# Attention in a fused transformer step: the row maximum's last reduction on GpSimd instead of VectorE

**Profiler page.** The page is one execution under the profiler, slowest core; times in us unless marked ns, Lnnn a source line. Parts: engine busy times, 40 slices in busy tenths (PEclk is TensorE's granted clock), DMA queues, the critical chain, the costliest instruction groups (busy, mean ns, idle before and its releaser), DMA issues. The chain is left out here.

```text
span 739.9 us, 18689 instructions
## 1 busy us (share of the span) xinstructions
PE 684.6 (93%) x7868; PEld 271.1 (37%) x7868; DVE 679.5 (92%) x815; ACT 638.5 (86%) x1171; POOL 158.3 (21%) x231
## 2 busy tenths in 40 slices
PE   3658999999999999999999999999999999998875
PEld 3534333333333333333333333333333333345654
DVE  6969999999999999999999999999999999875485
ACT  5657999999999999999999999999999999955345
POOL 6296562030003000300030003000300030121331
PEclk9988999999999999999999999999999999999998
DMA  4000000000000000000000000000000000000001
GB/s 124 8 2 15 16 16 16 15 16 16 16 16 16 16 16 17 16 16 16 16 16 16 17 16 16 16 16 16 16 16 15 16 16 9 8 2 1 1 0 58
DMA packets 41027, 12.81 MB, mean 17 GB/s; under 512 B 36464, under 2 KB 40688, under 8 KB 40944
## 3 DMA queue, kind: packets, MB, share of 16 engines
q1 hardware_dynamic: 40944, 11.62, 7.0%
HBM read 2.29 MB, written 1.05 MB: 5 GB/s over the span
## 5 line engine op out<-in xcount | busy, mean ns | idle before, releaser
L1219 DVE TENSOR_REDUCE mpart<-ps 128x2 f32<-128x1024 f32 x512 | 583.6, 1217 | 13.7 <-PE ps L813 13.7
L619 ACT ACTIVATE kn_raw<-ps 128x512 f32<-128x512 f32 x1024 | 554.2, 595 | 29.9 <-PE ps L878 10.5
L828 PE MATMUL ps<-kn_raw,vt 128*32 128x256 f32 x4096 | 327.6, 392 | 2.1 <-ACT kn_raw L608 2.0
L878 PE MATMUL ps<-qb,kb 64*128 64x256 bf16 x2048 | 203.6, 275 | 2.9 <-ACT kb L552 1.4
L813 PE MATMUL ps<-kb,qa 64*128 64x512 bf16 x1024 | 198.4, 385 | 4.8 <-DVE mpart L1219 3.7
L878 PEld LDWEIGHTS ps<-qb,kb 64*128 64x128 bf16 x2048 | 59.8, 94 | 215.3 <-ACT kn_raw L619 191.9
L828 PEld LDWEIGHTS ps<-kn_raw,vt 128*32 128x32 f32 x4096 | 80.9, 108 | 132.9 <-issue 72.6
L453 POOL CAST qn_raw<-negm 128x8 bf16<-128x8 f32 x32 | 7.0, 219 | 340.8 <-DVE negm L1231 340.8
L813 PEld LDWEIGHTS ps<-kb,qa 64*128 64x128 bf16 x1024 | 49.8, 93 | 52.1 <-DVE mpart L1219 10.7
L473 POOL TENSOR_TENSOR rsum<-first_raw,negone 128x32 f32<-128x32 f32 x7 | 38.0, 5433 | 98.5 <-ACT first_raw L599 98.5
L552 ACT ACTIVATE kb<-ps 128x1024 bf16<-128x1024 bf16 x16 | 15.9, 1022 | 11.8 <-PE ps L763 11.5
(11 more groups left out here) (119 smaller groups left out, 327.7 us busy)
## 6 DMA issues: line engine op xcount, KB each, us to landing
x<-x_dram SPq DMA_DIRECT2D x4, 256.0 KB, 6.0
qb<-qn_raw SPq DMA_TRANSPOSE x64, 2.4
out_dram<-x SPq DMA_DIRECT2D x4, 256.0 KB, 2.3
qa<-qn_raw SPq DMA_TRANSPOSE x62, 2.4
w<-w_dram SPq DMA_DIRECT2D x1, 641.0 KB, 7.4
w<-w_dram SPq DMA_DIRECT2D x1, 384.0 KB, 5.4
kc<-k_dram SPq DMA_DIRECT2D x1, 192.0 KB, 3.2
```

The lines of the kernel that those rows point to most:

```text
L619: act.activation(probs[:, j % PROBS, :], ps[:, bank(key), :], ACT.Exp, scale=SCALE).then_inc(ring_used, 1)
L828: last = pe.matmul(ps[32 * h:32 * h + 32, B_OUT, cols], vt[:, 2 * s + half, HQ * quad_of(n) + h, :], probs[:, j % PROBS, half * QW:(half + ...
L878: last = pe.matmul(ps[:, bank(key), half * QW:(half + 1) * QW], kb[rows, 2 * quad_of(n) + h // 2, tile * P:(tile + 1) * P], qb[rows, n % 2 ...
L1219: dve.tensor_reduce(mpart[:, n % 2, t, 2 * pr:2 * pr + 2, j], ps[:, B_PAIR + 2 * pr:B_PAIR + 2 * pr + 2, :], AX.X, ALU.max).then_inc(pair_ ...
```

**Old kernel.**

| | before |
|---|---|
| median of 3 runs | 742.36 us |
| profiled execution, its own time | 741.65 us |
| its span | 739.9 us |
| PE busy | 684.6 us (93%), 7868 instructions |
| DVE busy | 679.5 us (92%), 815 instructions |
| ACT busy | 638.5 us (86%), 1171 instructions |
| POOL (GpSimd) busy | 158.3 us (21%), 231 instructions |
| mean granted TensorE clock | 0.983 of full speed |
| DVE pair maxima L1219, 512 times | 583.6 us busy, 1217 ns each |
| ACT exponentials L619, 1024 times | 554.2 us busy, 595 ns each |

**Task.**

```python
x = x + attn_a(layernorm(x))      # softmax attention, 2048 tokens, 16 heads of 8 channels
x = x + ffn(layernorm(x))
x = x + attn_b(layernorm(x))      # linear attention
x = x + ffn(layernorm(x))
# attn_a, with q and k rotated:
attn = jnp.einsum('bhnd,bhmd->bhnm', q, k) * scale
attn = jax.nn.softmax(attn, axis=-1)
out = jnp.einsum('bhnm,bhmd->bhnd', attn, v)
```

**Change tried.** VectorE keeps the pair maxima only. GpSimd waits for a unit's sixteen pair maxima and takes the largest of the four partial maxima in two rounds, each as a + max(b - a, 0): a subtraction, a maximum with zero and an addition, each waiting for the one before. It then writes the negated maximum to `negm` and, in bf16, to the slot, and the remainder as before. VectorE waits, before it writes a buffer of `mpart` again, until GpSimd has finished with it.

```diff
+            def larger(to, a, b, over):
+                link(pool.tensor_tensor(over, b, a, ALU.subtract))
+                link(pool.tensor_scalar(over, over, 0.0, None, ALU.max))
+                link(pool.tensor_tensor(to, a, over, ALU.add))
             def put_max(n):                                   # on GpSimd
                 q = quad_of(n)
-                pool.wait_ge(neg_s, n + 1)
+                m = mpart[:, n % 2]
+                pool.wait_ge(pair_used, 2 * (n + 1) * STEPS)
+                larger(mhalf[:, :, :, :], m[:, :, :, 0:2], m[:, :, :, 2:4], excess[:, :, :, :])
+                larger(rowmax[:, :, :], mhalf[:, :, :, 0], mhalf[:, :, :, 1], excess[:, :, :, 0])
                 tiles = slice(first_tile(n), first_tile(n) + UT)
                 slot = qn[:, tiles, HQ * q:HQ * q + HQ, S_MAX]
-                link(pool.tensor_copy(slot, negm[:, n % 2]))
-                pool.tensor_tensor(qn[:, tiles, HQ * q:HQ * q + HQ, S_MAX + 1], negm[:, n % 2], slot,
+                pool.tensor_scalar(negm[:, :, :], rowmax[:, :, :], -1.0, None, ALU.mult)
+                link(pool.tensor_scalar(slot, rowmax[:, :, :], -1.0, None, ALU.mult))
+                pool.tensor_tensor(qn[:, tiles, HQ * q:HQ * q + HQ, S_MAX + 1], negm[:, :, :], slot,
                                    ALU.subtract).then_inc(max_s, 1)
             def take_max(g):                                  # on VectorE
                 n, s = divmod(g, STEPS)
                 j, t = divmod(s, UT)
+                if s == 0 and n >= 2:
+                    dve.wait_ge(max_s, n - 1)
                 for pr in range(2):
                     ...
-                if s == STEPS - 1:
-                    put_max(n)
-            def put_max(n):                                   # on VectorE
-                dve.wait_ge(pair_used, 2 * (n + 1) * STEPS)
-                if n >= 2:
-                    dve.wait_ge(max_s, n - 1)
-                dve.tensor_reduce(negm[:, n % 2], mpart[:, n % 2], AX.X, ALU.max, negate=True).then_inc(neg_s, 1)
```

More of the change, by code:

```diff
@@ L175, in build @@
         mpart = sb("mpart", [P, 2, UT, HQ, CHUNKS], F32)
-        negm = sb("negm", [P, 2, UT, HQ], F32)
+        mhalf = sb("mhalf", [P, UT, HQ, 2], F32)
+        excess = sb("excess", [P, UT, HQ, 2], F32)
+        rowmax = sb("rowmax", [P, UT, HQ], F32)
+        negm = sb("negm", [P, UT, HQ], F32)
         rsum = sb("rsum", [P, TPC, HQ, 2], F32)
@@ L263, in build @@
         pair_used = sem("pair_used")
-        neg_s = sem("max_reduced")
         max_s = sem("max_ready")
```

**Effect.** Run time went up by 1.9%.

The changed kernel takes 757.66 us (median of four runs, 752.99 to 759.62) beside 742.09 us of the kernel before: 1.0189 times as long (95% interval 1.0163 to 1.0216), slower by 15.6 us. In a later comparison it took 755.04 us (six runs, 751.44 to 756.98) beside 742.44 us, 1.0167 times (1.0142 to 1.0192).

The account below looks back on a forecast made before the run. VectorE was taken to set the pace in the attention units. From 742.4 us, 6.4 us came off for the removed reduction and 11 us were added for seven stalls, giving 747 us, between 739 and 753 us.

Parts of the forecast that it names:

- what the removal is worth: VectorE's small reduction costs 0.22 us per unit in line; removing it over roughly 29 VectorE-paced units gains 6.4 us.
- the chain and the wait: GpSimd's put_max grows 2.0 us; after scale_sums slack is a few tenths of a microsecond, so TensorE stalls 1.7 us or so.
- I count 1.6 us lost seven times, 11 us: After each of seven scale_sums, TensorE stalls and VectorE starves once its small backlog is gone: 1.6 us each, 11 us.
- In most units it has that much time in hand.: Outside the seven units after scale_sums, put_max can run 2.0 us longer without delaying the first score product.
- The other side: Transposes land over 1 us before TensorE needs them, or VectorE's backlog hides most stall: 737 us; faster by over 0.5%: 0.15.

**Why the prediction was right in its direction and wrong in its size.**

The forecast was 747 us, between 739 and 753 us; the median is 757.66 us, outside the range.

**The main cause.** The change is slower because GpSimd's longer chain makes TensorE wait for the query rows in seven units, those whose maximum GpSimd takes behind `scale_sums`, its scaling of finished sums, which holds it for over 5 us. With VectorE's reduction and the short chain put back in those seven units alone, the kernel took 740.39 us, 1.5 us less than the kernel before (741.91 us), where the changed kernel took 15.6 us more (757.66 beside 742.09 us). To these 17.1 us the 7 x 0.22 = 1.5 us that VectorE then pays again has to be added. The seven waits, with what follows them, cost 18.6 us, 2.7 us each. In the later comparison, where the changed kernel took 755.04 us beside 742.44 us, the same reckoning gives 15.6 us, 2.2 us each.

**Right: what the removal is worth.** The removal of VectorE's small reduction was put at 0.22 us in each of 29 units, 6.4 us. With the reduction gone and GpSimd's chain as short as before (part of the maximum left out), the kernel took 736.73 us beside 741.91 us: 5.2 us.

**Right: the chain and the wait.** GpSimd's chain from the first instruction of a unit's maximum to the last was put at 2.0 us longer; it is 2.09 us (2.62 against 0.53 us). The slack, the time by which the query rows came ahead of their use at such a place, was put at a few tenths of a microsecond; it was 0.27 us. The ground given for that, that the product was released by the transfer itself, was a misreading: in the kernel before that product came 1.11 us after the one ahead of it, as its neighbours do, and did not wait for the rows. So this size came out right in part by luck. TensorE was to stall 1.7 us or so; in six of the seven places it stood for 1.79 to 1.81 us. What counts for these small instructions is not their size: GpSimd's steps on 8 or 16 elements per partition take 0.20 to 0.26 us each and start about 0.30 us apart, while VectorE did the whole reduction in 0.19 us. The Trainium skill, in "GPSIMD Engine Reference", section 3.1, explains that a GpSimd instruction passes two software dispatch steps where VectorE has one; the trace agrees so far as size hardly mattered, 0.21 us for 16 elements and 0.20 us for 8. That the time goes into those steps no run here shows.

**Wrong: "I count 1.6 us lost seven times, 11 us".** This is the term that was mis-sized; it measured 15.6 to 18.6 us. The 1.6 us was right for a plain wait: VectorE lost 1.54 to 1.58 us in six of the seven. Two things were left out.

- The clock. In the first trace of the changed kernel the granted clock fell to the lower level, 1.2 GHz, behind six of the seven waits; the sums then took 1.08 us instead of 0.64 us per group of eight. In a second trace of the same kernel it fell behind one only. From one of the seven places to the next the first trace took 1.0 to 1.6 us longer than the second wherever only the first had a fall, 6.3 us in five, and the spans, 757.7 and 751.5 us, differ by 6.2 us. All nine falls between 100 and 640 us in the seven traces of this case stand behind a wait of TensorE for the query rows (1.12 to 3.30 us); where no such wait was over 1.04 us (the kernel before, the one with the short chain everywhere, the one with the seven units put right), there was none. But waits as long also passed without a fall, and dummy products on TensorE during the waits gained nothing: on one chip the kernel with six of them took 756.36 us and without them 755.04 us, the intervals overlapping. Over its ten runs the changed kernel took 756.67 to 759.62 us in the four with a mean clock of 0.976 or less, and 751.44 to 756.98 us in the other six. What the clock's share of the median is isn't settled. The Trainium skill, in "TensorE: Matmul & The Clock Gate", Part 1, says that the array runs at 1.2 GHz after idleness and at 2.4 GHz when busy; the rows agree on the two levels, 1.08 and 0.64 us for the same sums.
- The last of the seven. There the rows arrived later, and VectorE lost 2.76 us in one trace and 3.48 us in the other.

An estimate from these rows for the first trace: 11 us for seven plain waits, 1.2 us more at the last, and six falls at 1.26 us, the mean of the five, make 19.8 us. Reckoned like the median above, that execution (759.62 us) lost 20.5 us there.

**Wrong: "In most units it has that much time in hand."** Nearly, but not free: with the seven units put right, the long chain in the other 25 still cost 2.1 us: the kernel took 740.39 us, against 736.73 us with the short chain everywhere, and 1.5 us of that is VectorE's. In its trace TensorE waited 0.21 to 0.65 us for late query rows in five of these units, and not at all with the short chain. The prediction had put this term at nothing.

Together, by medians: -5.2 us from the removal, +2.1 us in the 25 units, +18.6 us in the seven make +15.5 us, beside +15.6 us measured. All three terms are differences between the same runs, so the sum comes out by construction and confirms none of them.

**The other side.** It was said that the kernel would end at 737 us if the rows came over 1 us before TensorE reached them. At the place read they came 0.27 us before.

**What to carry to other kernels.**

Before work moves to an idle engine, look at what waits for its answer: here the engine was busy for 21% of the span, and yet its chain ended last in seven places, behind a long instruction of its own. Read the slack there, the distance from the transfer's end to its first use, before and at its least; a chain that grows past it is paid by every engine behind the waiting one. Price a stall of TensorE above its own length, as the clock may fall behind it: here that took 1.0 to 1.6 us more than the 1.8 us of the stall.

**What the runs showed of the hardware.**

- In one execution a TensorE wait of 1.79 to 1.81 us was followed by a stretch at half clock in five of six places; in another execution of the same program, with waits of 1.81 to 1.83 us, in none of six. The longest waits, 2.68 and 3.30 us, came with one both times. With products of 64x512 on TensorE during the waits, the clock fell at one of the seven places in each of the two traces, where TensorE still waited 1.12 and 1.92 us.
- From the end of the two transposes to the product that waits for them it took 1.19 us as a rule; 2.09, 2.69 and 2.85 us were seen. The kernel before has late ones too, but no wait for them over 0.46 us between 100 and 640 us; it ran between 740.97 and 744.61 us in all its runs, the changed kernel between 751.44 and 759.62 us in ten.
